# Graph network kernel: attention closings in pieces of two tiles, row sort carried by quads into two PSUM banks, first attention bias as a 65th weight row

## The diff under test

- Closings: every whole-chunk VectorE instruction (weighting of sums and own rows, their addition, the bias, the last step of elu) is split into 7 instructions of two tiles. In the closings that lead to a next layer the small factors of chunk j+1 are computed before the elu step of chunk j.
- First attention layer: the bias is no longer added in the closing. It becomes a 65th row of the weight of the layer's table, met by a row of ones in the turned features; since the attention weights of a node sum to one, the bias comes out unchanged. The scores' columns of that row are zero.
- Row sort: the carried values go by quads (12 matmuls, a copy of 4 tiles) into two PSUM banks, where they went by half groups (24 matmuls, a copy of 8 tiles) into one. The wait for the earlier scatters stands before the copy of the first quad.

```diff
@@ -166,6 +166,16 @@
 
 def spans_of(ts):
     return slice(ts.start // SPAN, ts.stop // SPAN)
+
+
+PIECE = 2
+assert CHUNK % PIECE == 0
+
+
+def pieces(*arrays):
+
+    for t in range(0, CHUNK, PIECE):
+        yield [a[:, t:t + PIECE, :] for a in arrays]
 
 
 def by_span(a):
...
@@ -967,7 +976,7 @@
         middle = ph.sb("middle", [P, 1])
         ps_bc, ps_look = ([ph.ps(f"{name}{k}", [P, QT, P]) for k in B2] for name in ("ps_bc", "ps_look"))
         ps_table = ph.ps("ps_table", [P, BANK])
-        ps_fill = ph.ps("ps_fill", [P, OCT, D])
+        ps_fill = [ph.ps(f"ps_fill{k}", [P, 2 * QT, D]) for k in B2]
         loaded = [Tally(ph, f"loaded{k}", 1, 16) for k in G4]
         brought = [Tally(ph, f"brought{k}", 1, 32) for k in G4]
         ints = Tally(ph, "ints", 2 * n4)
@@ -983,8 +992,8 @@
         look_read = Tally(ph, "look_read", U, ahead=4)
         updated = Tally(ph, "updated", U, ahead=4)
         tabled = Tally(ph, "tabled", U, ahead=1)
-        fills = Tally(ph, "fills", 2 * n4, ahead=2 * n4)
-        carried = Tally(ph, "carried", 2 * n4, ahead=1)
+        fills = Tally(ph, "fills", U, ahead=U)
+        carried = Tally(ph, "carried", U, ahead=2)
         numbers = Tally(ph, "numbers", 5 * n4)
         placed = Tally(ph, "placed", n4)
         moved = [Tally(ph, f"moved{k}", 1, GT * 16, ahead=16) for k in G4]
...
@@ -1196,17 +1205,14 @@
             last.then_inc(looked.sem, 1)
 
         def pe_carry(e, it, q):
-            o, odd = divmod(q, 2)
-            if odd:
-                k = o // 2
-                e.wait_ge(brought[k].sem, brought[k].at(it, 1))
-                e.wait_ge(carried.sem, carried.at(it, o))
-                for i in range(OCT):
-                    t = (o % 2) * OCT + i
-                    for a in range(3):
-                        last = e.matmul(ps_fill[:, i, :], equal[k][:, t, :], value[k][:, t, a * D:(a + 1) * D],
-                                        start=a == 0, stop=a == 2)
-                last.then_inc(fills.sem, 1)
+            k, tiles = at(q)
+            e.wait_ge(brought[k].sem, brought[k].at(it, 1))
+            e.wait_ge(carried.sem, carried.at(it, q - 1))
+            for t in tiles:
+                for a in range(3):
+                    last = e.matmul(ps_fill[q % 2][:, t % QT, :], equal[k][:, t, :], value[k][:, t, a * D:(a + 1) * D],
+                                    start=a == 0, stop=a == 2)
+            last.then_inc(fills.sem, 1)
 
         def tensor(e):
             e.sem_inc(looked.sem, looked.ahead)
@@ -1239,13 +1245,11 @@
             e.activation(table[(q + 1) % 4][:, :], ps_table[:, 0:P], ACT.Copy).then_inc(tabled.sem, 1)
 
         def act_carry(e, it, q):
-            o, odd = divmod(q, 2)
-            if odd:
-                k, i = divmod(o, 2)
-                e.wait_ge(fills.sem, fills.at(it, o + 1))
-                if i == 0:
-                    e.wait_ge(moved[k].sem, moved[k].at(it, 0))
-                e.activation(rows[k][:, i * OCT:(i + 1) * OCT, 1:], ps_fill[:, :, :], ACT.Copy).then_inc(carried.sem, 1)
+            k, tiles = at(q)
+            e.wait_ge(fills.sem, fills.at(it, q + 1))
+            if q % QUADS == 0:
+                e.wait_ge(moved[k].sem, moved[k].at(it, 0))
+            e.activation(rows[k][:, slice(tiles.start, tiles.stop), 1:], ps_fill[q % 2][:, 0:QT, :], ACT.Copy).then_inc(carried.sem, 1)
 
         def scalar(e):
             e.sem_inc(bc_seen.sem, bc_seen.ahead)
@@ -1267,7 +1271,7 @@
 
             def group(it, k, tiles):
                 e.wait_ge(placed.sem, placed.at(it, k + 1))
-                e.wait_ge(carried.sem, carried.at(it, (k + 1) * 2))
+                e.wait_ge(carried.sem, carried.at(it, (k + 1) * QUADS))
                 for t in range(tiles):
                     if t % QT == 0:
                         e.sem_inc(begun.sem, 1)
@@ -2809,7 +2813,7 @@
         norm = LayerNormChunk(self, ph)
         w2_in, joined = ph.sem("w_in"), ph.sem("joined")
         lin2 = ChunkLinear(self, ph, "lin2", agg, w2[:, :], D, 2, lambda e, j: collect.ready(e, CHUNKS[j]))
-        opened = GatOpen(self, ph, 1, HEADS, CH, D, lambda j: hid[j % 2][:, :, :], norm.ready, ring=2)
+        opened = GatOpen(self, ph, 1, HEADS, CH, D, lambda j: hid[j % 2][:, :, :], norm.ready, ring=2, bias=ins["L2_gnn_b1"])
         groups = GroupTables(self, ph)
 
         def sync(e):
@@ -2863,7 +2867,7 @@
         HF = heads * ch
         FG = next_heads * next_ch + next_heads
         ph = Phase(self.nc, f"g{n}c")
-        close = GatClose(self, ph, heads, ch, *tables, out, ins[f"L2_gnn_b{n}"], ring=2)
+        close = GatClose(self, ph, heads, ch, *tables, out, ins[f"L2_gnn_b{n}"], ring=2, in_table=n == 1)
         elu = Elu(ph)
         closed = ph.sem("closed")
         opened = GatOpen(self, ph, n + 1, next_heads, next_ch, HF, lambda j: close.agg[:, CHUNKS[j], 0:FG],
@@ -2889,8 +2893,11 @@
 
         def vector(e):
             opened.fold(e)
+            close.factors(e, 0)
             for j in range(n_chunks):
-                close.vector(e, j)
+                close.weigh(e, j)
+                if j + 1 < n_chunks:
+                    close.factors(e, j + 1)
                 elu.vector(e, self.feat[:, CHUNKS[j], 0:HF], close.part[:, :, :])
                 e.sem_inc(closed, 1)
 
...
@@ -3120,6 +3127,9 @@
 
     def turned_rows(self, b, ts):
         return self.src_t[b % self.n_t][0:self.K, :, :] if self.keep is None else self.keep[:, ts, :]
+
+    def factor(self, b, ts):
+        return self.src_t[b % self.n_t][0:self.K + self.ones, :, :] if self.ones else self.turned_rows(b, ts)
 
     def tensor(self, e, j):
         def turn(b, ts):
@@ -3138,7 +3148,7 @@
             if b >= self.n_o:
                 e.wait_ge(self.out, (b - self.n_o + 1) * self.steps)
             for i in range(ts.stop - ts.start):
-                last = e.matmul(self.ps_o[b % self.n_o][:, i, :], self.turned_rows(b, ts)[:, i, :], self.weight,
+                last = e.matmul(self.ps_o[b % self.n_o][:, i, :], self.factor(b, ts)[:, i, :], self.weight,
                                 start=True, stop=True)
             last.then_inc(self.made, 1)
             if self.n_t == 1 and n + 1 < len(todo):
@@ -3281,7 +3291,9 @@
     def vector(self, e, a, tmp):
         n = self.calls(1)
         e.wait_ge(self.exped, n)
-        e.scalar_tensor_tensor(a, tmp, -1.0, a, ALU.add, ALU.max).then_inc(self.done, 1)
+        for to, below in pieces(a, tmp):
+            last = e.scalar_tensor_tensor(to, below, -1.0, to, ALU.add, ALU.max)
+        last.then_inc(self.done, 1)
         e.wait_ge(self.done, n)
 
 
...
@@ -3368,11 +3380,14 @@
         e.wait_ge(self.ve, self.c(1))
 
     def vector(self, e, j):
+        self.factors(e, j)
+        self.weigh(e, j)
+
+    def factors(self, e, j):
         ts, heads, ch, HF, ve, c = CHUNKS[j], self.heads, self.ch, self.HF, self.ve, self.c
         FG, FO = HF + heads, HF + 2 * heads
         own_h, a, e_own, top, inv = self.hid[j % self.ring], self.agg[:, ts, :], self.e_own[:, :, :], self.top[:, :, :], self.inv[:, :, :]
-        ea, eb, part = self.less[:, 0, :, :], self.less[:, 1, :, :], self.part[:, :, :]
-        f = self.kn.feat[:, ts, 0:HF]
+        ea, eb = self.less[:, 0, :, :], self.less[:, 1, :, :]
         if j == 0:
             e.wait_ge(self.small_in, 32)
         e.wait_ge(self.own_rows[j % self.ring], (j // self.ring + 1) * 16)
@@ -3395,13 +3410,29 @@
         e.tensor_tensor(ea, ea, inv, ALU.mult).then_inc(ve, 1)
         e.tensor_tensor(eb, eb, inv, ALU.mult).then_inc(ve, 1)
         e.wait_ge(ve, c(2))
-        e.tensor_tensor(by_head(a[:, :, 0:HF], heads), by_head(a[:, :, 0:HF], heads), over(ea, ch), ALU.mult).then_inc(ve, 1)
-        e.tensor_tensor(by_head(part, heads), by_head(own_h[:, :, 0:HF], heads), over(eb, ch), ALU.mult).then_inc(ve, 1)
+
+    def weigh(self, e, j):
+        ts, heads, ch, HF, ve, c = CHUNKS[j], self.heads, self.ch, self.HF, self.ve, self.c
+        own_h, a, part, f = self.hid[j % self.ring][:, :, 0:HF], self.agg[:, ts, 0:HF], self.part[:, :, :], self.kn.feat[:, ts, 0:HF]
+        ea, eb = self.less[:, 0, :, :], self.less[:, 1, :, :]
+        for rows, share in pieces(a, ea):
+            last = e.tensor_tensor(by_head(rows, heads), by_head(rows, heads), over(share, ch), ALU.mult)
+        last.then_inc(ve, 1)
+        for to, rows, share in pieces(part, own_h, eb):
+            last = e.tensor_tensor(by_head(to, heads), by_head(rows, heads), over(share, ch), ALU.mult)
+        last.then_inc(ve, 1)
         e.wait_ge(ve, c(2))
         e.sem_inc(self.used, 1)
-        e.tensor_tensor(f, a[:, :, 0:HF], part, ALU.add).then_inc(ve, 1)
+        for to, rows, own_part in pieces(f, a, part):
+            last = e.tensor_tensor(to, rows, own_part, ALU.add)
+        if self.in_table:
+            last.then_inc(self.done, 1)
+            return
+        last.then_inc(ve, 1)
         e.wait_ge(ve, c(1))
```

(40 more changed lines are left out.)

## What the kernel has to compute

```python
def gat_conv(x, ei, W, a_src, a_dst, b, heads, out_ch):
    h = (x @ W).reshape(n, heads, out_ch)
    alpha_src = jnp.sum(h * a_src, axis=-1)
    alpha_dst = jnp.sum(h * a_dst, axis=-1)
    src, dst = (ei[0], ei[1])          # with a self loop for each node
    e = jax.nn.leaky_relu(alpha_src[src] + alpha_dst[dst], 0.2)
    m = jax.ops.segment_max(e, dst, num_segments=n)
    ex = jnp.exp(e - m[dst])
    s = jax.ops.segment_sum(ex, dst, num_segments=n)
    alpha = ex / (s[dst] + 1e-16)
    out = jax.ops.segment_sum(alpha[:, :, None] * h[src], dst, num_segments=n)
    return out.reshape(n, heads * out_ch) + b
...
h = jax.nn.elu(gat_conv(h, ei, W1, as1, ad1, b1, HEADS, HC))   # 8 heads of 16
h = jax.nn.elu(gat_conv(h, ei, W2, as2, ad2, b2, HEADS, HC))   # 8 heads of 16
h = gat_conv(h, ei, W3, as3, ad3, b3, 1, OUT_DIM)              # 1 head of 64
h = h @ Wp + bp
h = h / jnp.maximum(jnp.linalg.norm(h, axis=-1, keepdims=True), 1e-12)
```

## Where the time went without the edit

| | |
|---|---|
| time, median of 3 | 18842.47 us (18819.45 to 18863.83) |
| profiled execution | 18827.96 us, its span 18826.3 us |
| granted TensorE clock, mean | 0.638 |
| GpSimd busy | 11043.2 us, 59% |
| VectorE busy | 8676.3 us, 46% |
| TensorE busy | 8320.3 us, 44% |
| ScalarE busy | 6001.9 us, 32% |
| row sort, main loop | from about 3305 to 6555 us of the span |
| closings of the attention layers | about 10090 to 10250, 12845 to 13000, 15580 to 15770 us |

### Its profile

How to read it: one execution, slowest core, us unless ns; L and a number is a source line. 1 busy time by engine, 2 the same in 40 slices (tenths; PEclk the granted TensorE clock), 3 DMA queues, 4 the chain that set the end, 5 groups by cost and what they waited for, 6 DMA issues and landing times. The chain is left out here.

```text
span 18826.3 us, 220786 instructions
## 1 busy us (share of the span) xinstructions
PE 8320.3 (44%) x51760; PEld 6719.5 (36%) x51888; DVE 8676.3 (46%) x30043; ACT 6001.9 (32%) x13649; POOL 11043.2 (59%) x11633
## 2 busy tenths in 40 slices
PE   4555552444444385343443444343444443444544
PEld 2333431333333384333332333333333332222223
DVE  5444443555555483445454445454444443222222
ACT  3555551333333373222222222222111111223322
POOL 4666656455455574666666666666666664555554
PEclk7777765666666696566666666665555555777777
DMA  5444432111111193444443444444333332222332
GB/s 172 147 148 148 149 126 67 59 60 60 59 57 60 49 328 113 135 138 140 139 142 114 137 140 140 137 139 96 87 87 88 86 86 53 87 88 90 91 89 73
DMA packets 933241, 2072.47 MB, mean 110 GB/s; under 512 B 430639, under 2 KB 457222, under 8 KB 892039
## 3 DMA queue, kind: packets, MB, share of 16 engines
q1 hardware_dynamic: 492023, 1019.05, 15.8%
q0 software_dynamic: 348560, 524.22, 12.0%
q10 hardware_dynamic: 92240, 525.31, 7.1%
HBM read 1165.51 MB, written 931.04 MB: 111 GB/s over the span
## 5 line engine op out<-in xcount | busy, mean ns | idle before, releaser
L119 POOL DMA_INDIRECT eg_got<-gat_table,edge_rows x4983 | 4766.4, 957 | 2724.6 <-issue 1423.8
L119 POOL DMA_INDIRECT e_got<-table,edge_rows x3322 | 3149.9, 948 | 2275.4 <-issue 1008.3
L1690 PE MATMUL eg_ps_sum<-eg_got,eg_equal 128*128 128x136 f32 (+1 forms) x9984 | 2254.7, 401 | 1237.4 <-ACT eg_equal L1821 1213.0
L1690 PEld LDWEIGHTS eg_ps_sum<-eg_got,eg_equal 128*128 128x128 f32 x9984 | 2148.5, 311 | 1298.9 <-ACT eg_outs L1705 1235.7
L124 POOL DMA_INDIRECT sorted_rows<-sort_rows,sort_dest x1661 | 1650.2, 993 | 1627.8 <-ACT sort_rows L1248 1022.7
L1705 ACT ACTIVATE eg_outs<-eg_ps_sum 128x544 f32<-128x544 f32 (+1 forms) x1248 | 680.5, 545 | 3167.3 <-DMA last<-e_outs 2694.2
L1794 DVE TENSOR_TENSOR eg_total<-eg_up,eg_ends_score 128x128 f32<-128x128 f32 (+1 forms) x312 | 89.7, 287 | 2685.1 <-remote 2231.0
L2187 DVE COPY e_x_t<-e_ps_x 96x512 f32<-96x512 f32 x416 | 284.2, 683 | 1919.9 <-DMA w_bias_b<-in_L_gnn_b1b 808.9
L704 PE MATMUL e_ps_count<-e_hot_lo,e_hot_hi 128*128 128x512 bf16 x1537 | 590.0, 514 | 1236.4 <-DVE e_hot_lo L549 622.7
L2175 PE MATMUL e_ps_second<-e_h_t,w_w_mid 128*128 128x512 f32 x832 | 537.0, 732 | 1315.8 <-DVE e_run L2195 852.5
L1195 PE MATMUL sort_ps_look<-sort_table,sort_hot_t 128*128 128x128 f32 x3328 | 758.0, 364 | 443.7 <-issue 406.8
(11 more groups left out here) (521 smaller groups left out, 21540.6 us busy)
## 6 DMA issues: line engine op xcount, KB each, us to landing
shares<-eg_outs ACTq DMA_DIRECT2D x208, 1152.0 KB
eg_equal_b<-equal_d SPq DMA_DIRECT2D x312, 512.0 KB
feat<-values SPq DMA_DIRECT2D x312, 448.0 KB
sums<-e_outs ACTq DMA_DIRECT2D x104, 1024.0 KB
values<-e_zeros_b SPq DMA_DIRECT2D x104, 768.0 KB
values_q<-e_zeros_b SPq DMA_DIRECT2D x104, 768.0 KB
sort_value<-values_q SPq DMA_DIRECT2D x104, 768.0 KB
e_value<-values SPq DMA_DIRECT2D x104, 768.0 KB
```

The costliest lines, as they stand in the source:

```text
L119: return e.indirect_dma_start(out, None, table, bass.IndirectOffsetOnAxis(ap=index, axis=0), **kw)
L1690: last_i = e.matmul(ps_sum[q % 2][:, i, 0:FG], equal[q % 4][:, i, :], got[k][:, t, :], start=True, stop=True)
```

## Timing with the edit

The kernel needs nearly the same time, 0.31% more.

| | before | after |
|---|---|---|
| median | 18839.27 us (11 runs) | 18903.97 us (11 runs) |
| range | 18819.45 to 18863.83 us | 18878.43 to 18921.24 us |
| ratio | | 1.0031, 95% interval 1.0022 to 1.0041 |
| span of the profiled execution | 18826.3 us | 18905.0 us |

A forecast was written before the change was run, and what follows sets the result against it. It took each sort group to cost its scatters, a landing and two pipeline steps, gathers to pace two closings and VectorE the third. +260 - 63 + 10, about +200 us, gave 19,040 us, range 18,690 to 19,120.

The forecast's parts named there:

- +260 us for the sort: Row sort: moving the waiting copy to a group's first quad costs 2.5 us more for each of 104 groups.
- -63 us for two closings: First two closings: pieces, hidden factor chain and one addition less free about 4.5 us a chunk over 14 chunks.
- third pipeline step: Row sort: three steps follow the waiting copy instead of two, 9.6 us against 7.05 us.
- the way to the other side: Row sort: if the landing follows GpSimd's burst, smaller tail saves 0.9 us a group, -90 us; kernel 18,700 us; faster 0.40.
- The closings' first step: Closings: 14 gathers take 23.2 us, undisturbed 17.4; the slow ones (2.42 us) coincide with 2 us VectorE instructions.
- The second step: Closings: each chunk gets about 4.5 us shorter, -63 us over 14 chunks of two closings.
- +10 in the third: Third closing, taken as bound by VectorE: more, smaller instructions cost about 10 us.

## Review

### Why the prediction was wrong

**Slower was forecast and slower it is, but by 200 us where about 65 were measured (ratio 1.0031), and both main terms of the sum, +260 us for the sort and -63 us for two closings, had the wrong sign. That the direction came out is luck.** The main cause of the slowdown is the cutting of VectorE's instructions in the attention closings into pieces of two tiles. Those long instructions used to hold GpSimd's gathers up now and then. Without them the gathers run unbroken, and beside such a run, and for some us behind it, VectorE, ScalarE and TensorE nearly stand. The three closings became 166 us longer in the trace; with the instructions whole again and all else of the change kept, the kernel took 0.9941 of the time before instead of 1.0031.

**The sort's step, forecast +260 us, came out as a gain.** The prediction took ScalarE's 18.5 us stand before the first copy of a group for the wait on earlier scatters that stands there in the code, and concluded that moving this copy one quad ahead would put a third pipeline step behind it. The trace after refutes it: 101 of the 104 long stands are now before the second quad's copy, which has no such wait. The first of them lasted 18.58 us, 16.6 of these after its own matmuls had ended, and until 2.6 us after GpSimd's burst of scatters. By this reading ScalarE stands because GpSimd is scattering, wherever its program happens to be; no run changed the scatters to show it. What the change does there is to shorten the work behind the burst: 12 matmuls and a 0.38 us copy where there were 24 and one of 0.60. The time between two bursts fell from 10.88 to 10.14 us, 0.74 us a group, and the row sort took 3176 us instead of 3254. With the sort's part alone the kernel took 0.9951 of the time before (0.9934 to 0.9968), 83 us less. That is about the -90 us which the prediction gave as the way to the other side, for about its reason, and it should have been weighed by one more row: in the kernel before, the copy of the second group of the very first turn, whose buffer no scatter had used yet, already stood 18.88 us (3338.06). A wait that is met from the start can't hold anything.

**The closings' first step, that the gathers get faster, was right.** In closing 1, 98 gathers took 122 us instead of 155, the longest 1.17 us instead of 2.71. The traces show what had held them: in the kernel before, a gather that began just after a VectorE instruction of 2.03 us with two inputs in SBUF took 2.71 us and ended 0.8 us after it; an undisturbed one took 0.94 us. The Trainium skill, "SBUF — State Buffer", section "Who interferes with whom", says that a VectorE instruction with two SBUF inputs contends with a GpSimd instruction that reads SBUF; the gather reads its row numbers there, and the trace agrees.

**The second step, that the chunk then gets shorter, failed.** The prediction took the gathers for what bounds a closing, and took 4.5 us a chunk off, -63 us in two closings and +10 in the third. In the changed kernel the chunks of closing 1 are 31.2 us apart where they were 23.2. In 75 us beside 60 gathers ScalarE ran 11 instructions and TensorE 42 matmuls, where 75 us of the kernel before had 66 and 141. Pieces of one step start 0.7 or 1.4 us apart, and ScalarE stands 16.31 us before it copies a batch whose matmuls had ended well before that stand. Nor is it over with the gathers: VectorE and TensorE ran nothing for 15 us more. The third closing took 227.9 us instead of 177.3, a loss of 50.6 us where 10 were forecast; but the same whole-chunk code took 138.7 and 196.3 us in two other kernels, so this one number is rough, while the first two closings took 175 to 187 us with whole instructions and 235 to 248 with pieces. The gathers finish earlier and the engines that are to use them later.

**The rivals.** That VectorE's new order (next chunk's factors before elu) makes ScalarE and VectorE wait for each other: with the old order put back the kernel still took 1.0028 of the time before (1.0015 to 1.0041). That seven times as many instructions are slow by themselves: with a rest for landing after every fourth gather, and all pieces kept, seven pieces took 2.42 us beside gathers and the kernel 0.9981 (0.9971 to 0.9991), 0.5% less than without the rests. Whole instructions beside gathers without a rest were not run, so it isn't shown that the run needs pieces beside it to do harm. The factors' place and the bias row cost nothing that shows: whole instructions with both of them gave 0.9941 (0.9924 to 0.9957), the old closings with the new sort 0.9951 (0.9934 to 0.9968), intervals that overlap.

**What stays open.** Nothing here shows what inside the chip makes the other engines stand beside an unbroken run of indirect DMAs. Full DMA engines don't explain it: they were 25% busy in that stretch, and 2% in the 15 us behind it, in which it went on. TensorE's granted clock doesn't either: it was 0.52 there and 0.50 in the second closing of the kernel before, which had no such stretch. Nor did it end with a late load of instructions: the instruction queues moved no packet from 10023 to 10113 us, and ScalarE and VectorE were at full pace again from 10107 and 10111. What shows is that the standstill outlasts the run, by 2.6 us behind 16 scatters, and by about 15 and 13 us behind the 98 gathers of the first two closings, as if something had piled up; that is a guess. How long a run has to be wasn't measured. Of the sort's part, the second bank and the smaller blocks weren't tried apart, and neither was the bias row.

### What to carry to other kernels

Where GpSimd issues indirect DMAs back to back, look in the timeline beside the run and right behind it for other engines whose independent instructions start 0.7 or 1.4 us apart, or that stand for 16 us under an unrelated DMA's name: there the run itself is the first suspect, and an interrupted run can be worth more than a faster one (here 0.5%). A stage isn't bound by its gathers merely because they fill it; before taking the hindrance off them, ask what the hindrance did for the others. A wait that stands in the code next to a stall is only its cause if the stall is missing where the wait is met beforehand; the first turn of a loop is the place to look.

### What the runs showed that was not expected

- Beside unbroken gathers the other engines' instructions start in steps of about 0.7 us: 0.71 or 1.4 us between 0.42 us pieces on VectorE. ScalarE's stand before a copy was 16.31 us in the changed kernel and 16.31 us again with the old order.
- The standstill outlasts the run: the last gather of closing 1 started at 10091.8 us, and ScalarE copied its next two batches at 10101.3 and 10107.0, and ran at full pace only from there.
- The third closing's length varies from kernel to kernel, even where its code is the same. From its first gather to its last chunk's maximum it took 177 us before, 196 us with the sort's part alone (its own code unchanged), 139 us with whole instructions (also its old code), and 228 us after the change. In the kernel before, VectorE's 0.17 us instructions there already start 1.4 us apart for a while (15653.56, 15654.97, 15656.36 us), beside gathers of 0.95 us:

```profile
15654.97 0.17 DVE L3648 TENSOR_SCALAR g3c_norm_err<-g3c_norm_err 128x14 f32<-128x14 f32 x1 [1.17 <-DVE g3c_norm_err L3646]
15656.36 0.17 DVE L3650 TENSOR_TENSOR g3c_norm_inv<-g3c_norm_inv,g3c_norm_err 128x14 f32<-128x14 f32 x1 [1.21 <-DVE g3c_norm_err L3648]
```

  Once the changed kernel's third closing is past its standstill, the same two start 0.21 us apart (15733.87 and 15734.08).
